# Layer norms of seven stages moved into the stages' own programs

## The chip, the cores and the metric

The kernel runs on 1 core of one Trainium2 chip. The metric is the device time of one execution in microseconds; before the change its median is 5543.31 us over 3 runs (5541.22 to 5543.95). Lower is better.

## The reference, cut to what matters

The reference sends a residual x of 2048 rows and 128 columns, float32, through eight sublayers. Each but the third adds f(layernorm(x)) to x; the third (a recurrence) has a norm of another kind, inside.

```python
def _layernorm(x, axis=-1, eps=1e-05):
    m = jnp.mean(x, axis=axis, keepdims=True)
    v = jnp.var(x, axis=axis, keepdims=True)
    return (x - m) / jnp.sqrt(v + eps)
```

The sublayers f in order, with the names that the kernel's tiles carry: linear attention (lin); a mixture of 15 routed experts, top 3, and 2 shared blocks, which also adds its own input (moe3); the recurrence (rec); a local transformer of 6 layers, 16 heads, window 32 (l1f); causal attention with a null key (null); a mixture of 8 experts, top 2 (moe2); causal attention with a ghost term in the softmax's sum (ghost); a local transformer of 2 layers, 8 heads, window 64 (l3f).

## The kernel before, in words

The five engines and the DMA queue of SP each have a program written out by hand, with semaphores between them. `Core` holds what lives across stages: the residual X (16 tiles of 128 rows by 128 columns), H (the normed residual, same layout), HT (H transposed, 128 by 2048) and an identity. A `Stage` opens tiles and semaphores; inside it one `nc.Block()` holds the engines' programs. At the end of the block all engines meet (line 113 for the norm's), and when the stage is left its semaphores are cleared and all engines meet again (line 58).

Seven of the eight sublayers are two stages one after another: `layer_norm` and the sublayer proper. In `layer_norm` VectorE takes 16 statistics (line 117), 16 aggregations (L120), adds eps (L122); ScalarE takes the root (L133); VectorE the reciprocal (L124) and 16 instructions that write H (L127); TensorE transposes each H tile as it comes (L143) into four PSUM banks, and ScalarE copies each filled bank to HT (L136). SP and GpSimd have nothing to do in it. The next stage begins behind the two meetings of the engines: SP issues the loads of that stage's weights and constants (lin L191 to L194, moe3 L343 to L348, l1f and l3f L988 to L995, null L1957 to L1969, moe2 L2406 and L2408, ghost L1663 to L1666), and the engines wait for a count of landed loads, on the last of all the small loads.

What then comes first in each stage: lin projects on TensorE (L203) while ScalarE computes a sigmoid and an exponential for a gate (L234, L236; each needs its function table loaded) and then squares each projected tile (L241). moe3 and moe2 begin with narrow gate matmuls (L367, L2432); moe3 also adds H to X on GpSimd (L360). Both cast constants to bfloat16 on VectorE (L487, L488; L2503, L2504). l1f and l3f clear buffers on GpSimd (L1005, L1007), cast a mask and the identity (L1490, L1491) and transpose H on TensorE themselves (L1046); they do not read the HT that the norm wrote but use its memory for their own. null projects and rotates (L2182, L2292, L2293; additions on GpSimd, L2019) and sets a PSUM bank to zero on VectorE at its start (L2280). ghost adds a bias row to X on GpSimd (L1674), casts the mask and the identity on VectorE (L1839, L1840), and TensorE's keys and queries (L1697, L1701) wait for both casts.

The recurrence is left as it is. It has its own norm inside its program (statistics L741), beside its loads (L625, L627); its 1320 steps go round ScalarE (L727), TensorE (L678) and VectorE (L769).

Of the kernel before, what the change touches and what calls it, by code (L numbers as in the profile page):

```python
# [12 lines left out]
ALU = mybir.AluOpType  # L13
ACT = mybir.ActivationFunctionType
# [85 lines left out]
def layer_norm(core, name, eps=1e-5):  # L100

    nc, X, H, HT = core.nc, core.X, core.H, core.HT
    with Stage(core, name) as s:
        stats = s.sb("stats", [P, TILES, 6])
        moments = s.sb("moments", [P, TILES, 2])
        variance = s.sb("variance", [P, TILES])
        deviation = s.sb("deviation", [P, TILES])
        rstd = s.sb("rstd", [P, TILES])
        turned = [s.ps(f"turned{c}", [P, BANK]) for c in range(CHUNKS)]
        stats_ready, moments_ready = s.sem("stats_ready"), s.sem("moments_ready")  # L110
        variance_ready, deviation_ready = s.sem("variance_ready"), s.sem("deviation_ready")
        rstd_ready, h_ready, turned_ready = s.sem("rstd_ready"), s.sem("h_ready"), s.sem("turned_ready")
        with nc.Block() as block:
            @block.vector
            def _(dve):
                for t in range(TILES):
                    dve.bn_stats(stats[:, t, :], X[:, t, :]).then_inc(stats_ready, 1)
                for t in range(TILES):
                    dve.wait_ge(stats_ready, t + 1)
                    dve.bn_aggr(moments[:, t, :], stats[:, t, :]).then_inc(moments_ready, 1)  # L120
                dve.wait_ge(moments_ready, TILES)
                dve.tensor_scalar(variance[:, :], moments[:, :, 1], eps, None, ALU.add).then_inc(variance_ready, 1)  # L122
                dve.wait_ge(deviation_ready, 1)
                dve.reciprocal(rstd[:, :], deviation[:, :]).then_inc(rstd_ready, 1)  # L124
                dve.wait_ge(rstd_ready, 1)
                for t in range(TILES):
                    dve.tensor_scalar(H[:, t, :], X[:, t, :], moments[:, t, 0:1], rstd[:, t:t + 1],  # L127
                                      ALU.subtract, ALU.mult).then_inc(h_ready, 1)

            @block.scalar  # L130
            def _(act):
                act.wait_ge(variance_ready, 1)
                act.activation(deviation[:, :], variance[:, :], ACT.Sqrt).then_inc(deviation_ready, 1)  # L133
                for c in range(CHUNKS):
                    act.wait_ge(turned_ready, c + 1)
                    act.copy(HT[:, c * BANK:(c + 1) * BANK], turned[c][:, :])  # L136

            @block.tensor
            def _(pe):
                for t in range(TILES):  # L140
                    pe.wait_ge(h_ready, t + 1)
                    c, k = t // PER_BANK, t % PER_BANK
                    turn = pe.transpose(turned[c][:, k * P:(k + 1) * P], H[:, t, :], core.ident[:, :])  # L143
                    if k == PER_BANK - 1:
                        turn.then_inc(turned_ready, 1)

def linear_attention(core):  # L150
# [7 lines left out]
    with Stage(core, "lin") as s:  # L158
# [9 lines left out]
        norm = s.sb("norm", [P, TILES, 2 * HEADS])  # L168
# [16 lines left out]
                                                       s.sem("update_ready"), s.sem("added"))  # L185
        q4 = qkv[:, :, 0:D].rearrange("p t (h e) -> p t h e", h=HEADS)
        k4 = qkv[:, :, D:2 * D].rearrange("p t (h e) -> p t h e", h=HEADS)
        with nc.Block() as block:
# [43 lines left out]
            def _(act):  # L232
                act.wait_ge(loaded, 4 * DMA)
# [10 lines left out]
                act.activation(norm[:, :, :], norm2[:, :, :], ACT.Sqrt).then_inc(norm_ready, 1)  # L244
# [7 lines left out]
            def _(dve):  # L252
                for t in range(TILES):
# [4 lines left out]
                dve.tensor_scalar(norm[:, :, :], norm[:, :, :], 1e-12, None, ALU.max).then_inc(floor_ready, 1)  # L258
                dve.wait_ge(floor_ready, 1)
                dve.reciprocal(rnorm[:, :, :], norm[:, :, :]).then_inc(rnorm_ready, 1)  # L260
# [29 lines left out]
def mixture_top3(core):  # L290
# [9 lines left out]
    with Stage(core, "moe3") as s:  # L300
# [28 lines left out]
        yT_ready, back_ready, skipped, added = s.sem("yT_ready"), s.sem("back_ready"), s.sem("skipped"), s.sem("added")  # L329
        w1 = [pack[k][:, 0:FF].rearrange("p (f m) -> p f m", m=P) for k in range(SLOTS)]  # L330
# [8 lines left out]
        with nc.Block() as block:  # L339
# [18 lines left out]
            @block.gpsimd  # L358
            def _(pool):
                pool.tensor_tensor(X[:, :, :], X[:, :, :], H[:, :, :], ALU.add).then_inc(skipped, 1)  # L360

            @block.tensor
            def _(pe):
                pe.sem_inc(pair_done, 1)
                pe.wait_ge(small_loaded, 6 * DMA)
# [2346 lines left out]
```

## Time and profile before

| | |
|---|---|
| median of 3 runs | 5543.31 us |
| profiled execution, its own time | 5536.21 us |
| its span in the profile | 5534.4 us |
| mean granted TensorE clock | 0.957 |
| busy share of the span: TensorE, VectorE, ScalarE, GpSimd | 86%, 64%, 58%, 27% |
| instructions | 141016 |

A busy share is an average over eight stages that have different limits. Times in the rows below are counted in microseconds from the span's start. In the timeline, consecutive instructions of a line are merged (x16), and the length is then that of the whole run of them; the bracket gives the idle time of the engine before and what ended it.

### The profile page before, as it was taken

To read this page: it belongs to the slowest core of one execution; us is meant where nothing else is said; L and a number is where in the kernel's file an instruction comes from. 1 tells how busy PE (TensorE), PEld (TensorE's weight loads), DVE (VectorE), ACT (ScalarE), POOL (GpSimd) and SP (SyncE) were. 2 spreads that over 40 slices of the span, in tenths; PEclk is the share of its full clock that TensorE was granted. 3 is DMA by queue.
4 is the path that set the end of the run, shared out by engine and by line. 5 is a ranking of instruction groups with operands and counts; after the bars stand their busy time and mean duration, and the time that the engine had idled before them with its cause. 6 is when DMAs were issued, how large, how long until landed. Compare 5 with 4: busy or idle time off the path is not lost. (4 is left out here: it accounts for less than half of the span.)

```text
span 5534.4 us, 141016 instructions
## 1 busy us (share of the span) xinstructions
PE 4746.4 (86%) x55006; PEld 2931.1 (53%) x55006; DVE 3514.5 (64%) x7381; ACT 3184.6 (58%) x6362; POOL 1470.6 (27%) x1064
## 2 busy tenths in 40 slices
PE   6999999688898888978889668867999999996787
PEld 3349999556565555646556412224444444444554
DVE  4349999677574766747567477743655565554554
ACT  3348888556565655656556446652655555554554
POOL 0010000165463655646456200100000000003442
PEclk8999999899999999999999889978999999998999
DMA  0000000022121221212212100000000000002221
GB/s 23 15 20 0 0 0 0 36 55 68 52 61 52 64 74 44 61 52 66 65 51 61 58 21 19 13 13 7 3 3 3 3 3 3 3 1 62 68 57 48
DMA packets 100488, 181.59 MB, mean 33 GB/s; under 512 B 22401, under 2 KB 30032, under 8 KB 98757
## 3 DMA queue, kind: packets, MB, share of 16 engines
q1 hardware_dynamic: 100164, 176.95, 11.5%
q8 instruction: 244, 4.00, 0.3%
q14 instruction: 80, 0.65, 0.0%
HBM read 46.45 MB, written 4.19 MB: 9 GB/s over the span
## 5 line engine op out<-in xcount | busy, mean ns | idle before, releaser
L1076 PE MATMUL l1f_bank<-l1f_pack_a,l1f_x_tile 128*128 128x512 f32 x1152 | 602.3, 638 | 71.8 <-DVE l1f_turned_qk L967 38.0
L678 PE MATMUL rec_bank<-rec_state,rec_a 128*128 128x128 f32 x5280 | 619.8, 277 | 17.7 <-issue 9.6
L678 PEld LDWEIGHTS rec_bank<-rec_state,rec_a 128*128 128x128 f32 x5280 | 600.0, 192 | 35.0 <-ACT rec_state L727 18.1
L727 ACT ACTIVATE rec_state<-rec_inner 128x256 f32<-128x256 f32 x1320 | 529.4, 418 | 109.9 <-DVE rec_inner L769 85.1
L1780 ACT COPY ghost_probsT<-ghost_bank 128x512 f32<-128x512 f32 (+1 forms) x584 | 320.5, 556 | 434.4 <-PE ghost_bank L1730 432.4
L769 DVE TENSOR_TENSOR rec_inner<-rec_bank,rec_drive 128x256 f32<-128x256 f32 x1320 | 534.6, 421 | 42.1 <-PE rec_bank L678 23.3
L1812 DVE TENSOR_SCALAR_CACHE_REDUCE ghost_probs<-ghost_bank 128x512 f32<-128x512 f32 (+3 forms) x624 | 359.6, 616 | 242.3 <-PE ghost_bank L1721 242.3
L972 POOL TENSOR_TENSOR l1f_turned_qk<-l1f_turned_qk,l1f_rnorm 128x1024 f32<-128x1024 f32 x192 | 366.9, 1912 | 277.0 <-DVE l1f_turned_qk L967 209.6
L2249 ACT ACTIVATE null_probsT<-null_bank 128x512 f32<-128x512 f32 (+3 forms) x640 | 307.4, 533 | 191.7 <-PE null_bank L2133 184.3
L1730 PEld LDWEIGHTS ghost_bank<-ident,ghost_probs 128*128 128x128 f32 x2160 | 229.2, 141 | 321.6 <-issue 248.2
L1730 PE MATMUL ghost_bank<-ident,ghost_probs 128*128 128x128 f32 x2160 | 356.5, 287 | 43.8 <-DVE ghost_probs L1829 43.8
L2308 DVE TENSOR_REDUCE null_tops<-null_bank 128x2 f32<-128x1024 f32 (+1 forms) x320 | 323.7, 1056 | 64.1 <-PE null_bank L2093 62.6
L1076 PEld LDWEIGHTS l1f_bank<-l1f_pack_a,l1f_x_tile 128*128 128x128 f32 x1152 | 198.6, 198 | 274.1 <-issue 111.4
L1742 PE MATMUL ghost_bank<-ghost_probsT,ghost_v 128*64 128x256 f32 (+1 forms) x2304 | 342.4, 389 | 0.6 <-DVE ghost_oT L1832 0.6
L1435 DVE TENSOR_REDUCE l1f_norm<-l1f_squares 128x8 f32<-128x512 f32 x384 | 252.5, 678 | 128.7 <-ACT l1f_squares L1314 114.4
L1721 PE MATMUL ghost_bank<-ghost_kT,ghost_qT 64*128 64x512 f32 (+3 forms) x1280 | 322.4, 580 | 10.1 <-issue 10.1
L960 POOL TENSOR_TENSOR l1f_turned_qk<-l1f_raw,l1f_turn 128x1024 f32<-128x1024 f32 x96 | 226.2, 2356 | 362.7 <-ACT l1f_raw L1318 342.5
L1005 POOL MEMSET l3f_kT<- 128x768 f32 x2 | 1.4, 738 | 1148.1 <-POOLq L58 1148.1
L1786 ACT ACTIVATE ghost_probs<-ghost_probs,ghost_bias 128x256 f32<-128x256 f32 (+14 forms) x240 | 300.9, 1256 | 0.8 <-DVE ghost_bias L1817 0.5
L1314 ACT ACTIVATE l1f_squares<-l1f_bank 128x512 f32<-128x512 f32 x384 | 235.5, 613 | 92.2 <-PE l1f_bank L1076 91.4
L1095 PE MATMUL l1f_bank<-ident,l1f_turned_qk 128*128 128x128 f32 x1536 | 204.3, 276 | 83.4 <-ACT l1f_oT L1351 62.2
L1335 ACT ACTIVATE l1f_lognorm<-l1f_norm 128x32 f32<-128x32 f32 x96 | 22.1, 230 | 411.9 <-DVE l1f_norm L1486 411.9
(420 smaller groups left out, 9503.7 us busy)
## 6 DMA issues: line engine op xcount, KB each, us to landing
l1f_v_window<-l1f_v SPq DMA_DIRECT2D x576, 128.0 KB, 2.3
l1f_v_window<-l1f_v SPq DMA_DIRECT2D x384, 64.0 KB, 2.0
l1f_pack_a<-in_l1f_pack_a SPq DMA_DIRECT2D x6, 2176.0 KB, 8.4
l3f_v_window<-l3f_v SPq DMA_DIRECT2D x64, 192.0 KB, 2.8
l3f_v_window<-l3f_v SPq DMA_DIRECT2D x64, 128.0 KB, 2.4
moe_pack<-in_l_pack SPq DMA_DIRECT2D x17, 257.0 KB, 2.7
l3f_v_window<-l3f_v SPq DMA_DIRECT2D x64, 64.0 KB, 2.0
l1f_pack_f<-in_l1f_pack_f SPq DMA_DIRECT2D x6, 601.0 KB, 3.9
```

The costliest lines, as they stand in the source:

```text
L678: mm = pe.matmul(bank[g][:, k * CUTS:(k + 1) * CUTS], a[:, j, :], left, start=(k == 0), stop=(k == GB - 1), skip_group_check=True)
L727: act.activation(group(state, g)[:, :, l, 1:], inner[g][:, :, :], ACT.Tanh).then_inc(state_ready[g], 1)
L769: dve.tensor_tensor(inner[g][:, :, :], bank[g][:, 0:GB * CUTS].rearrange("p (b c) -> p b c", c=CUTS), group(drive, g)[:, :, l, :], ALU.add ...
L972: return eng.tensor_tensor(x, x, rnorm[:, h0:h0 + HEADS].unsqueeze(2).to_broadcast([P, HEADS, HEAD]), ALU.mult)
L1076: return pe.matmul(bank[:, to, :], x_tile[b][:, :], w_qkv[:, at + c * BANK:at + (c + 1) * BANK], start=True, stop=True)
L1721: pe.matmul(bank[:, s_slot(what, p, i, j, par), 0:keys], qT[head(par), i * P:(i + 1) * P], kT[head(par), j * BANK:j * BANK + keys], start= ...
L1730: mm = pe.transpose(bank[:, t_slot(what, p, i, j), (n - begin) * P:(n - begin + 1) * P], probs_of(i)[:, n % 2, n // 2 * P:(n // 2 + 1) * P ...
L1742: mm = pe.matmul(by_tile(bank[head(par), OUT, skip * P:2 * P]), v[:, j, head(par)], probsT[:, 2 * i % KEPT + skip:2 * i % KEPT + 2, j, par ...
L1780: act.copy(probsT[:, i % KEPT].rearrange("p k h m -> p (k h) m")[:, begin:stop, :], by_tile(bank[:, t_slot(what, p, i, j), 0:(stop - begin ...
L1812: dve.tensor_scalar(probs_of(i)[:, par, j * BANK:j * BANK + keys], bank[:, s_slot(what, p, i, j, par), 0:keys], SCALE, HUGE, ALU.mult, ALU ...
L2249: act.activation(probsT[:, i % NB, par, begin:BANK], bank[:, KEYS + j % 3, begin:BANK], ACT.Exp, scale=SCALE).then_inc(exp_ready, 1)
L2308: dve.tensor_reduce(tops[:, p % 2, t, :, b], bank[:, at:at + 2, 0:keys], AX.X, ALU.max).then_inc(ring_free, 1)
```

## The change

`layer_norm` as a stage is gone. A class `Norm` makes the same tiles and semaphores (and one semaphore more, for HT) inside the sublayer's stage, and its four methods are called in the programs of VectorE, ScalarE and TensorE. The PSUM banks for the transposes are some of the stage's own. New waits order what was ordered by the engines' meeting. In the local transformers only the H part is called; the transposes into HT are left out.

```diff
-def layer_norm(core, name, eps=1e-5):
-    ...
+class Norm:
+    def __init__(self, s, core, eps=1e-5):
+        ...
+    def on_vector(self, dve):
+        X, H = self.core.X, self.core.H
+        for t in range(TILES):
+            dve.bn_stats(self.stats[:, t, :], X[:, t, :]).then_inc(self.stats_ready, 1)
+        for t in range(TILES):
+            dve.wait_ge(self.stats_ready, t + 1)
+            dve.bn_aggr(self.moments[:, t, :], self.stats[:, t, :]).then_inc(self.moments_ready, 1)
+        dve.wait_ge(self.moments_ready, TILES)
+        dve.tensor_scalar(self.variance[:, :], self.moments[:, :, 1], self.eps, None, ALU.add).then_inc(self.variance_ready, 1)
+        dve.wait_ge(self.deviation_ready, 1)
+        dve.reciprocal(self.rstd[:, :], self.deviation[:, :]).then_inc(self.rstd_ready, 1)
+        dve.wait_ge(self.rstd_ready, 1)
+        for t in range(TILES):
+            dve.tensor_scalar(H[:, t, :], X[:, t, :], self.moments[:, t, 0:1], self.rstd[:, t:t + 1],
+                              ALU.subtract, ALU.mult).then_inc(self.h_ready, 1)
+
+    def root(self, act):
+        act.wait_ge(self.variance_ready, 1)
+        act.activation(self.deviation[:, :], self.variance[:, :], ACT.Sqrt).then_inc(self.deviation_ready, 1)
+
+    def turn(self, pe, banks):
+        for t in range(TILES):
+            pe.wait_ge(self.h_ready, t + 1)
+            c, k = t // PER_BANK, t % PER_BANK
+            turn = pe.transpose(banks[c][:, k * P:(k + 1) * P], self.core.H[:, t, :], self.core.ident[:, :])
+            if k == PER_BANK - 1:
+                turn.then_inc(self.turned_ready, 1)
+
+    def keep(self, act, banks):
+        for c in range(CHUNKS):
+            act.wait_ge(self.turned_ready, c + 1)
+            act.copy(self.core.HT[:, c * BANK:(c + 1) * BANK], banks[c][:, :]).then_inc(self.HT_ready, 1)
@@ linear_attention, the same pattern in moe3, null, moe2 and ghost @@
+        norm = Norm(s, core)
+        banks = [proj[0], proj[1], turned[0], turned[1]]
             def _(pe):
+                norm.turn(pe, banks)
                 pe.wait_ge(loaded, 4 * DMA)
+                pe.wait_ge(norm.HT_ready, CHUNKS)
             def _(act):
+                norm.root(act)
+                norm.keep(act, banks)
                 act.wait_ge(loaded, 4 * DMA)
             def _(dve):
+                norm.on_vector(dve)
                 for t in range(TILES):
                     dve.wait_ge(squares_ready, t + 1)
@@ mixture_top3, GpSimd @@
+                pool.wait_ge(norm.h_ready, TILES)
                 pool.tensor_tensor(X[:, :, :], X[:, :, :], H[:, :, :], ALU.add).then_inc(skipped, 1)
@@ local_transformer @@
                 for c in range(2):
+                    pe.wait_ge(norm.h_ready, PER_BANK * (c + 1))
                     turn_z(c, OUT + c)
+                pe.wait_ge(norm.h_ready, TILES)
                 with pe.Fori(0, LAYERS) as l:
...
+                norm.root(act)
                 act.wait_ge(constants, 3 * DMA)
             def _(dve):
+                norm.on_vector(dve)
...
@@ ghost_attention @@
                 pool.wait_ge(loaded, 4 * DMA)
+                pool.wait_ge(norm.h_ready, TILES)
                 pool.tensor_tensor(X[:, :, :], X[:, :, :], wo_b[:, :].unsqueeze(1).to_broadcast([P, TILES, D]),
...
+                norm.on_vector(dve)
                 dve.wait_ge(loaded, 4 * DMA)
                 dve.tensor_copy(mask[:, :], mask32[:, :]).then_inc(cast, 1)
                 dve.tensor_copy(ident16[:, :], core.ident[:, :]).then_inc(cast, 1)
@@ null_attention @@
                 for n in range(2 * CHUNKS):
                     which, c = n % 2, n // 2
+                    pe.wait_ge(norm.HT_ready, c + 1)
...
             def _(dve):
-                dve.memset(bank[:, OUT, :], 0.0).then_inc(out_zeroed, 1)
+                norm.on_vector(dve)
                 dve.wait_ge(loaded, LOADS * DMA)
...
                 dve.wait_ge(cleared, 3)
+                dve.wait_ge(norm.HT_ready, CHUNKS)
+                dve.memset(bank[:, OUT, :], 0.0).then_inc(out_zeroed, 1)
@@ build @@
-        lambda core: (layer_norm(core, "n0"), linear_attention(core)),
+        lambda core: linear_attention(core),
...
```

In the local transformers VectorE's program begins with the norm, and the counts that it raises for others at its start (among them the one that lets SP issue the load of pack_f, L995) now come behind it.

## Rows read from the trace of the kernel before

**Rows 1.** Timeline, norm n6 and head of ghost: start, length, engine, line, what, [idle<-releaser]

```profile
3857.32 3.19 DVE L117 BATCH_NORM_STATS2 n_stats<-X 128x6 f32<-128x128 f32 x16 [0.81 <-PEq L58]
...
3862.36 4.19 DVE L127 TENSOR_SCALAR H<-X,n_moments,n_rstd 128x128 f32<-128x128 f32 x16
...
3866.97 0.59 ACT L136 COPY HT<-n_turned 128x512 f32<-128x512 f32 x1 [0.29 <-PE n_turned L143]
3868.22 0.33 SPq L1663 DMA_DIRECT2D ghost_pack<-in_l3a_pack  x1
...
3873.86 0.23 DVE L1839 CAST ghost_mask<-ghost_mask 128x128 bf16<-128x128 f32 x1 [7.31 <-DMA ghost_wo<-in_l3a_wo]
3873.90 4.53 POOL L1674 TENSOR_TENSOR X<-X,ghost_wo_b 128x2048 f32<-128x2048 f32 x1 [174.00 <-DMA ghost_wo<-in_l3a_wo]
3874.00 4.52 DVE L1840 CAST ghost_ident<-ident 128x128 bf16<-128x128 f32 x1
...
3878.61 2.05 PE L1697 MATMUL ghost_bank<-HT,ghost_pack 128*128 128x512 f32 x2 [11.69 <-DVE ghost_ident L1840]
```

**Rows 2.** Timeline, head of the recurrence

```profile
379.12 3.19 DVE L741 BATCH_NORM_STATS2 rec_stats<-X 128x6 f32<-128x128 f32 x16 [0.87 <-PEq L58]
```

**Rows 3.** Timeline, end of norm n1 and head of moe3

```profile
71.51 0.59 ACT L136 COPY HT<-n_turned 128x512 f32<-128x512 f32 x1 [0.29 <-PE n_turned L143]
...
79.42 7.01 PE L367 MATMUL moe_up<-moe_gw,HT 128*128 128x15 f32 x32 [7.95 <-DMA moe_pick<-in_l_pick]
```

**Rows 4.** Timeline, end of norm n5 and head of moe2

```profile
3721.26 0.59 ACT L136 COPY HT<-n_turned 128x512 f32<-128x512 f32 x1 [0.44 <-PE n_turned L143]
...
3732.61 6.99 PE L2432 MATMUL moe_bank<-moe_rw,HT 128*128 128x8 f32 x32 [11.39 <-DMA moe_ew<-in_l_ew]
```

**Rows 5.** Timeline, start of norm n3 and head of l1f

```profile
1068.38 1.28 ACT L133 ACT_TABLE_LOAD   x1 [17.48 <-PEq L58]
...
1079.34 0.33 SPq L988 DMA_DIRECT2D l1f_tables<-in_l1f_tables  x1
...
1089.22 0.23 DVE L1490 CAST l1f_masks<-l1f_masks 128x128 bf16<-128x128 f32 x1 [11.58 <-DMA l1f_masks<-in_l1f_masks]
```

**Rows 6.** Timeline, end of norm n0 and head of lin

```profile
18.21 0.59 ACT L136 COPY HT<-n_turned 128x512 f32<-128x512 f32 x1 [0.44 <-PE n_turned L143]
...
23.51 0.20 ACT L234 ACTIVATE lin_gate<-lin_const 128x1 f32<-128x1 f32 x1 [2.74 <-DMA lin_same_head<-in_l_same_head]
...
25.21 0.38 ACT L241 ACTIVATE lin_squares<-lin_proj 128x256 f32<-128x256 f32 x1
```

**Rows 7.** Timeline, start of norm n4 and head of null

```profile
3125.35 1.28 ACT L133 ACT_TABLE_LOAD   x1 [5.15 <-PEq L58]
...
3136.45 0.35 SPq L1957 DMA_DIRECT2D null_w<-in_l2a_w  x1
...
3148.63 3.78 PE L2182 MATMUL null_bank<-HT,null_w 128*128 128x512 f32 x4 [13.49 <-DMA null_ident<-in_ident]
```

**Rows 8.** Timeline, start of norm n7 and head of l3f

```profile
5015.44 1.28 ACT L133 ACT_TABLE_LOAD   x1 [10.46 <-PEq L58]
...
5026.53 0.33 SPq L988 DMA_DIRECT2D l3f_tables<-in_l3f_tables  x1
```

**Rows 9.** Timeline, null: VectorE's result and GpSimd's start on it

```profile
3153.13 0.68 DVE L2293 TENSOR_TENSOR null_probsT<-null_bank,null_tables 128x512 f32<-128x512 f32 x1
...
3153.89 1.27 POOL L2019 TENSOR_TENSOR null_probsT<-null_probsT 128x512 f32<-128x512 f32 x1 [14.82 <-DVE null_probsT L2293]
```

**Rows 10.** Windows: stretch, busy time by engine, granted clock, DMA; n1's transposes, moe3's gate

```profile
69.30:71.50 2.20, 2.17 (x10) 1.32 (x8) 1.79 (x7) 1.17 (x2) 0.00 (x0) 0.69 0.00 0
...
83.00:86.40 3.40, 3.40 (x17) 3.32 (x16) 0.00 (x0) 0.00 (x0) 0.00 (x0) 0.50 0.00 0
```

**Rows 11.** Instructions that read HT: ns shortest/median/longest, first and last start

```profile
L1697 PE MATMUL ghost_bank<-HT,ghost_pack x64: 592/595/1193, 3878.6 to 4863.1; 128*128 128x512 f32 x64
```

**Rows 12.** Page, costliest groups: count, busy us, mean ns, idle before and its releaser

```profile
L727 ACT ACTIVATE rec_state<-rec_inner 128x256 f32<-128x256 f32 x1320 | 529.4, 418 | 109.9 <-DVE rec_inner L769 85.1
```

More of the change, by code:

```diff
@@ L97, in _ @@
                 sp.wait_ge(stored, DMA)
-def layer_norm(core, name, eps=1e-5):
[L102 to L145, printed above, removed]
@@ L167, in linear_attention @@
         norm2 = s.sb("norm2", [P, TILES, 2 * HEADS])
-        norm = s.sb("norm", [P, TILES, 2 * HEADS])
+        length = s.sb("length", [P, TILES, 2 * HEADS])
         rnorm = s.sb("rnorm", [P, TILES, 2 * HEADS])
@@ L243, in _ @@
                 act.wait_ge(norm2_ready, TILES)
-                act.activation(norm[:, :, :], norm2[:, :, :], ACT.Sqrt).then_inc(norm_ready, 1)
+                act.activation(length[:, :, :], norm2[:, :, :], ACT.Sqrt).then_inc(norm_ready, 1)
                 for c in range(CHUNKS):
@@ L329, in mixture_top3 @@
         yT_ready, back_ready, skipped, added = s.sem("yT_ready"), s.sem("back_ready"), s.sem("skipped"), s.sem("added")
+        norm = Norm(s, core)
         w1 = [pack[k][:, 0:FF].rearrange("p (f m) -> p f m", m=P) for k in range(SLOTS)]
@@ L364, in _ @@
                 pe.sem_inc(pair_done, 1)
+                norm.turn(pe, down)
                 pe.wait_ge(small_loaded, 6 * DMA)
+                pe.wait_ge(norm.HT_ready, CHUNKS)
                 for t in range(TILES):
@@ L448, in gelu_pair @@
                                        bias=b1[slot][:, f:f + 1]).then_inc(hidden_ready, 1)
+                norm.root(act)
+                norm.keep(act, down)
                 act.wait_ge(gate_step, 2)
@@ L901, in local_transformer @@
         biased, z_added = s.sem("biased"), s.sem("z_added")
+        norm = Norm(s, core)
         w_qkv = pack_a[:, 0:3 * INNER]
@@ L1380, in step @@
                         raw_out(n0, t, KC, QKC)
+                norm.root(act)
                 act.wait_ge(constants, 3 * DMA)
@@ L1644, in ghost_attention @@
         probs_ready, o_ready, oT_ready = s.sem("probs_ready"), s.sem("o_ready"), s.sem("oT_ready")
+        norm = Norm(s, core)
+        banks = [bank[:, c, :] for c in range(CHUNKS)]
         wq, wk, wv, bv = (pack[:, k * D:(k + 1) * D] for k in range(4))
@@ L1754, in run @@
                                 mm.then_inc(s_ready, 1)
+                norm.turn(pe, banks)
+                pe.wait_ge(norm.HT_ready, CHUNKS)
                 pe.wait_ge(loaded, 4 * DMA)
@@ L1787, in run @@
                                                accum_out=total[:, i % 2, j:j + 1]).then_inc(exp_ready, 1)
+                norm.root(act)
+                norm.keep(act, banks)
                 run(0, 0, EARLY)
@@ L1931, in null_attention @@
                                                                      s.sem("allT_ready"), s.sem("y_ready"), s.sem("added"))
+        norm = Norm(s, core)
+        banks = [bank[:, 4 + c, :] for c in range(CHUNKS)]
         LOADS = 10
@@ L2174, in y_chunk @@
                     mm.then_inc(y_ready, 1)
+                norm.turn(pe, banks)
                 pe.wait_ge(loaded, LOADS * DMA)
@@ L2219, in third @@
                     act.copy(split[:, n % SPLITS, 2, :], left[:, n % 2, :]).then_inc(part_ready[2], 1)
+                norm.root(act)
+                norm.keep(act, banks)
                 act.wait_ge(cleared, 2)
@@ L2279, in _ @@
             def _(dve):
-                dve.memset(bank[:, OUT, :], 0.0).then_inc(out_zeroed, 1)
+                norm.on_vector(dve)
                 dve.wait_ge(loaded, LOADS * DMA)
@@ L2395, in mixture_top2 @@
         hidden_ready, weighted_ready, lowered, added = s.sem("hidden_ready"), s.sem("weighted_ready"), s.sem("lowered"), s.sem("added")
+        norm = Norm(s, core)
+        banks = [bank[:, 4 + c, :] for c in range(CHUNKS)]
         SHARED_UNITS = CHUNKS * SHARED_BLOCKS
@@ L2428, in lower_unit @@
                     mm.then_inc(lowered, 1)
+                norm.turn(pe, banks)
                 pe.wait_ge(loaded, LOADS * DMA)
+                pe.wait_ge(norm.HT_ready, CHUNKS)
                 for t in range(TILES):
@@ L2466, in activate @@
                     act.activation(hidden[:, k, :], bank[:, 2 * k, :], function).then_inc(hidden_ready, 1)
+                norm.root(act)
+                norm.keep(act, banks)
                 act.wait_ge(scored, 1)
@@ L2481, in _ @@
             def _(dve):
+                norm.on_vector(dve)
                 done = [0]
@@ L2547, in build @@
     sublayers = [
-        lambda core: (layer_norm(core, "n0"), linear_attention(core)),
-        lambda core: (layer_norm(core, "n1"), mixture_top3(core)),
+        lambda core: linear_attention(core),
+        lambda core: mixture_top3(core),
         recurrence,
-        lambda core: (layer_norm(core, "n3"), local_transformer(core, "l1f", 6, 16, 32)),
-        lambda core: (layer_norm(core, "n4"), null_attention(core)),
-        lambda core: (layer_norm(core, "n5"), mixture_top2(core)),
-        lambda core: (layer_norm(core, "n6"), ghost_attention(core)),
-        lambda core: (layer_norm(core, "n7"), local_transformer(core, "l3f", 2, 8, 64)),
+        lambda core: local_transformer(core, "l1f", 6, 16, 32),
+        lambda core: null_attention(core),
+        lambda core: mixture_top2(core),
+        lambda core: ghost_attention(core),
+        lambda core: local_transformer(core, "l3f", 2, 8, 64),
     ]
```

11 lines of the change are left out of this document (9 added, 2 removed).

## The prediction

> **What bounds the kernel now.** I read the timeline around each of the seven layer norms first, then the granted clock there, then the page for the loops. The page's busy shares say nothing about this change: it touches about 20 us at the head of each of seven stages, and there the engines wait in turn. What the reader is to see is one chain per stage: norm, barrier, weight loads, first work, each starting when the one ahead has ended.
>
> In the ghost stage [rows 1] VectorE begins the statistics at 3857.32; H is complete at 3862.36 + 4.19 = 3866.55, HT at 3866.97 + 0.59 = 3867.56. Only then, 0.66 us later and past the norm's barriers, SP issues the stage's first load (3868.22). The loads have landed at 3873.86, 5.64 us after that, when two casts on VectorE and the bias addition on GpSimd are released together. The cast of the identity, as wide as the mask's of 0.23 us, stands until GpSimd is done (3874.00 + 4.52 = 3878.52), and TensorE begins at 3878.61. So a stage pays norm + 0.66 + loads + first use, and the norm itself takes 9.2 us to H and 10.2 to HT in each of the seven.
>
> **The change, part by part.** The norm's instructions stay what they are; the norm's own two barriers go, and the loads that SP issues (4 in lin, 9 in moe3, 5 in l1f and l3f, 12 in null, 9 in moe2, 5 in ghost before its per-pair ones) move in front of the norm. A stage then begins at the later of norm and loads. That loads and norm can run side by side is shown by the recurrence, which has its norm inside the stage already: its statistics, beside seven loads and the memsets of GpSimd, take the same 3.19 us [rows 2] as those in [rows 1].
>
> *Where the norm ends last (lin, moe3, moe2).* moe3: HT is complete at 71.51 + 0.59 = 72.10, and the gate matmuls begin at 79.42 [rows 3]; with the loads landed they follow the HT by some 0.05 us: 7.3 us gained. moe2: 3721.26 + 0.59 = 3721.85 against 3732.61 [rows 4]: 10.7. In lin ScalarE is late next. Its two table loads for the gate were half hidden: the first lay in the wait for the loads; now it comes behind the last copy of HT. The copy ends at 18.80; + 1.28 for the table (the price of one stands in [rows 5], ScalarE's load ahead of the norm's root) and the same 1.70 from the gate's sigmoid to the first squares (25.21 - 23.51) gives 21.78 instead of 25.21 [rows 6]: 3.4, not the 4.7 that TensorE alone would gain. In moe3 and moe2 the moved table load lies beside 7 us of gate matmuls.
>
> *Where the loads end last (l1f, null, l3f).* These load a table of 2 MB. l1f: from the first issue at 1079.34 to the first cast at 1089.22 are 9.88 us, against 9.2 to H; so all moves ahead by the distance from the norm's start to SP's first issue, 1079.34 - 1068.38 = 11.0 [rows 5]. null: its loads take 3148.63 - 3136.45 = 12.18 against 10.3 for HT; 3136.45 - 3125.35 = 11.1 [rows 7]. l3f: 5026.53 - 5015.44 = 11.1 [rows 8]. In l1f and l3f the sixteen transposes and four copies into HT are dropped too; they were on the chain for only 1.0 us, which is inside these sums. There SP's load of pack_f waits for a count that VectorE now raises behind the norm; it and the windows of v queued behind it are first needed after projections that this does not delay, so I cost it at nothing (and some bandwidth for the tables is freed, up to half a us). In null the memset of the output bank moves from the stage's first instant to behind the rotary steps, with a new wait for HT; behind it stand the maxima, which wait for stacked queries that come through DRAM anyway; cover gone, it would be half a us.
>
> *ghost, the open place.* The bias addition on GpSimd now waits for H alone, and the two casts follow the last H instruction on VectorE: the same three instructions meet again. On GpSimd the lag behind a VectorE result is 0.08 us (3153.13 + 0.68 to 3153.89 [rows 9]), so it begins at about 3866.63. On VectorE instructions of this kind follow each other at 4.19/16 = 0.26 us, the mask's cast then starts at about 3866.21 + 0.26 = 3866.47 and the identity's 0.14 later as in [rows 1], at 3866.61. That is 0.02 ahead of GpSimd, less than I can resolve, and a satisfied wait for the loads stands between. Behind GpSimd: 3866.63 + 4.53 + 0.09 + 0.09 = 3871.34, a gain of 3878.61 - 3871.34 = 7.3. Ahead of it: TensorE begins at HT, 3867.6, a gain of 11.0. I take 7.3, as the meeting before went that way with 0.10 between them, and keep both ends. (The Trainium skill, SBUF — State Buffer, Who interferes with whom, says that of a cast in a two-port mode and a GpSimd instruction the one that issues first holds the shared port pair to its end and the other fully blocks. The 4.52 us agree. By it the order of issue decides, so the change would keep the block or lose it whole, and either end above is possible.) In moe3 the addition of H on GpSimd meets two casts as well, but the next thing that VectorE has to do there waits 7 us for the gate matmuls, longer than the 4.5 of a block: nothing.
>
> *Exits.* Eight more semaphores are cleared at each stage's end. The whole exit of a norm, with seven, took 0.66, so the bounds are 0 and 4.6 over seven stages; each clears a range at once, so near the low end: -0.4.
>
> *TensorE's clock.* Through the transposes the granted clock is 0.50 (1.2 GHz) and rises at their end in some norms (0.69 over 69.30 to 71.50), after which it falls again in the wait for loads; during the gate matmuls it stays at 0.50 [rows 10]. A matmul of 512 columns takes 592 ns at the higher level and up to 1193 at the lower [rows 11]. Now work follows the transposes at once in lin, moe3 and moe2. Lower bound 0: the clock behaves as before. Upper bound: the 7.0 us of gate matmuls in two stages at half, 7, and as much again for what was cold behind them and in lin: 14. That narrow matmuls never raised the clock in 7 us speaks for the low end: +2.
>
> Sum: 3.4 + 7.3 + 11.0 + 11.1 + 10.7 + 7.3 + 11.1 = 61.9; - 0.4 + 2.0 = 63.5 us. The profiled execution took 5536.21 with a span of 5534.4, so its like would span 5470.9. The median of the runs is 7.1 above it; the saving is taken off the median: 5543.3 - 63.5 = 5479.8.
>
> **The rivals.**
> A, ghost's cast gets in first: 3.7 more, and as TensorE then goes from transposes straight into the 512-column products, 1 to 2 us of clock: 5474.6. For it: 0.02 us; against it: the order before.
> B, the clock stays up through the gate matmuls of moe3 and moe2 and in lin: 8 to 12 more, 5470. For it: the rise at the end of the transposes [rows 10]; against it: only in some norms, and the narrow matmuls.
> C, the loads gain nothing, since they land late when issued early, or something holds SP: only exits remain, 7 x 0.66 + 2 x 1.0 = 6.6, giving 5536.7, no change. Against it: the recurrence's statistics and loads side by side [rows 2].
> D, slower: the code of every stage moves, and a loop that takes its instructions a little late loses at each turn. The recurrence is the place: 1320 steps on ScalarE, each handing over to VectorE and TensorE [rows 12], so a price of 0.05 us at a step is 66 us and eats the gain; above that the kernel is slower, at 0.06 by 16, 5559. For it: that chain has no slack in which a late instruction hides. Against it: none of these instructions is changed, and waits there end with the engine ahead, not with instruction fetch.
>
> **How the numbers follow.** Forecast 0.47, A 0.32, B 0.12, C 0.04, D 0.05. The likeliest gives 5479.8. The range 5467 to 5488 takes in A and B at the low end; at the high end the clock's 2 us missing, dearer exits, and one load-bound stage gaining half of its 11. About 0.2 per cent, 11 us, is what a measurement can tell: C counts as no change with half of its chance or a little more, its rest as faster. Faster 0.93, same 0.03, slower 0.04 (a little of D stays within 0.2 per cent).
>
> **What would show it.** First use of each stage counted from the norm's first instruction: lin's squares 13.4 us after the statistics begin, the gate matmuls 10.3 (moe3) and 10.4 (moe2), null's products 12.2, the casts of l1f 9.9, ghost's keys 14.0 if blocked and 10.3 if not. The identity's cast in ghost lasting 4.5 or 0.2 us tells the forecast from A; a granted clock above 0.50 in the gate matmuls is B; loads landing later than before after their issue are C; a changed pace of ScalarE's recurrence steps is D. The forecast is wrong if the sum over the seven heads is not what the span loses.

## The result and the profile after

The changed kernel takes 5476.3 us, the median of four runs (5471.4 to 5489.5), beside 5543.6 for the kernel before on the same chip: a ratio of 0.9886 (95% interval 0.9872 to 0.9900), 67 us faster. The forecast was 5479.8. The profiled execution took 5479.0, with a span of 5477.2, and is 57.2 us shorter in span than that of before. So the steps are held against 57.2, not against the 67 of the medians: the profiled execution of before lay 7 us under its median, that of after 3 above. One execution of the changed kernel, beside the last pair of runs below, took 7834 us at a granted clock of 0.61; it is left out of every figure.

Timeline of the changed kernel at the heads of the seven stages (start, length, engine, line, what, [idle before <- what ended it]):

```profile
21.66 0.37 ACT L244 ACTIVATE lin_squares<-lin_proj 128x256 f32<-128x256 f32 x1
...
66.06 1.14 DVE L498 CAST moe_pick<-moe_pick 45x1920 bf16<-45x1920 f32 x1
66.23 5.48 POOL L366 TENSOR_TENSOR X<-X,H 128x2048 f32<-128x2048 f32 x1 [65.28 <-DVE H L125]
...
67.44 4.56 PE L375 MATMUL moe_up<-moe_gw,HT 128*128 128x15 f32 x32 [0.77 <-ACT HT L143]
...
1054.87 3.19 DVE L115 BATCH_NORM_STATS2 l1f_norm_stats<-X 128x6 f32<-128x128 f32 x16 [1.33 <-PEq L58]
...
1064.75 0.23 DVE L1506 CAST l1f_masks<-l1f_masks 128x128 bf16<-128x128 f32 x1 [0.66 <-DMA l1f_masks<-in_l1f_masks]
...
3123.19 1.98 PE L2210 MATMUL null_bank<-HT,null_w 128*128 128x512 f32 x4 [0.87 <-DMA null_ident<-in_ident]
...
3690.86 6.97 PE L2468 MATMUL moe_bank<-moe_rw,HT 128*128 128x8 f32 x32 [0.77 <-ACT HT L143]
...
3824.92 0.22 DVE L1863 CAST ghost_mask<-ghost_mask 128x128 bf16<-128x128 f32 x1
3825.05 0.22 DVE L1864 CAST ghost_ident<-ident 128x128 bf16<-128x128 f32 x1
3825.15 4.52 POOL L1693 TENSOR_TENSOR X<-X,ghost_wo_b 128x2048 f32<-128x2048 f32 x1 [156.36 <-DVE H L125]
...
3826.06 0.70 PE L1716 MATMUL ghost_bank<-HT,ghost_pack 128*128 128x512 f32 x1 [0.68 <-ACT HT L143]
...
4976.19 0.26 DVE L1506 CAST l3f_masks<-l3f_masks 128x192 bf16<-128x192 f32 x1 [0.94 <-DMA l3f_masks<-in_l3f_masks]
```

Read it against the groups of before. TensorE in moe3, moe2 and ghost now waits for ScalarE's last copy of HT where it waited for a DMA or for a cast [rows 1, 3, 4]. l1f, null and l3f still wait for their loads, but for 0.7 to 0.9 us [rows 5, 7]. A stage's head is the time from the norm's first instruction to the first use, in us:

| stage | before | after | gained | forecast |
|---|---|---|---|---|
| lin, squares | 16.79 | 13.32 | 3.5 | 3.4 |
| moe3, gate | 17.57 | 10.52 | 7.1 | 7.3 |
| l1f, casts | 20.81 | 9.88 | 10.9 | 11.0 |
| null, products | 23.25 | 10.50 | 12.8 | 11.1 |
| moe2, gate | 21.15 | 10.53 | 10.6 | 10.7 |
| ghost, keys | 21.29 | 10.29 | 11.0 | 7.3 |
| l3f, casts | 20.55 | 10.16 | 10.4 | 11.1 |
| sum | | | 66.2 | 61.9 |

The span lost 57.2. So 9.0 us were given back behind the heads: l1f 11.8, ghost 3.1, l3f 2.6, the recurrence 0.8 and moe2 0.2 lost, null 5.7, moe3 2.4 and lin 1.4 gained. Ghost's and null's are no more than one program varies by: in a repeat of the changed kernel (below) the part behind ghost's head was 5.1 us shorter than here, and 1.9 shorter than in the kernel before; null's was 4.5 longer than here.

TensorE's granted clock was higher behind three heads in this execution, as the windows show (columns as in [rows 10]; the granted clock is the third last, 1.00 for 2.4 GHz and 0.50 for 1.2 GHz). moe3's gate and ghost's first products in the changed kernel:

```profile
67.40:72.10 4.70, 4.56 (x32) 4.48 (x32) 0.06 (x1) 1.20 (x1) 4.31 (x1) 0.79 0.00 0
...
3826.00:3834.00 8.00, 7.94 (x27) 3.75 (x28) 1.60 (x10) 5.18 (x8) 3.67 (x1) 1.00 0.00 1
```

ghost's and null's first products, in the kernel before:

```profile
3878.60:3886.60 8.00, 7.99 (x18) 3.63 (x19) 0.66 (x5) 3.09 (x5) 0.00 (x0) 0.70 0.01 2
...
3148.60:3160.00 11.40, 11.37 (x34) 6.20 (x35) 4.07 (x7) 1.97 (x4) 4.55 (x4) 0.81 0.04 8
```

and null's in the changed one:

```profile
3123.20:3134.60 11.40, 11.40 (x44) 6.54 (x44) 6.16 (x9) 3.06 (x6) 6.43 (x5) 1.00 0.07 11
```

moe3's gate keeps a mean of 0.79 where it had 0.50, and takes 4.56 us instead of 7.01 [rows 3]; moe2's stayed at 6.97. In null TensorE comes straight from the norm's transposes and does 44 products where it did 34 in the same 11.4 us.

Only ghost's is steady. moe3's gate in the repeat of the same program, at a clock of 0.50 again:

```profile
67.25 6.98 PE L375 MATMUL moe_up<-moe_gw,HT 128*128 128x15 f32 x32 [0.77 <-ACT HT L143]
```

In the ten profiles with the norms moved (this one and nine below) the gate takes 4.5 to 5.2 us in five and 6.98 in five; null's first products run at 1.00 in two and at 0.84 to 0.87 in eight; ghost's run at 1.00 in eight, and there the time from its first keys to those of the next pair of heads is 113.7 us, against 115.3 to 116.0 in the four profiles (two with the norm unmoved) at 0.70 to 0.79.

**Where l1f lost 11.8 us.** The adds of a tile (VectorE, H from l1f_bank) give a layer a mark per tile. In the inner loop the marks lie 16.2 to 16.3 us apart in both kernels. (Below, l1f's body is the time from its cast of the identity to the first instruction of the next norm.) The loss lies in the unrolled steps around it: the last tile's mark comes 9.77 us after the one before it in all six layers of before, and 11.5 to 12.2 in all six of after. TensorE in layer 1 behind the first of these two marks, before:

```profile
1721.39 0.19 PE L1175 MATMUL l1f_bank<-l1f_masks,l1f_ident 128*128 128x64 bf16 x1 [0.47 <-DVE H L1475]
1721.51 1.48 PE L1179 MATMUL l1f_bank<-l1f_v_window,l1f_probsT 64*32 64x64 f32 x128
1722.92 0.66 PE L1046 MATMUL l1f_bank<-ident,H 128*128 128x128 f32 x4
1723.42 1.88 PE L1073 MATMUL l1f_bank<-l1f_squares,l1f_mean_of 128*128 128x512 f32 x4
```

and after:

```profile
1699.79 0.19 PE L1187 MATMUL l1f_bank<-l1f_masks,l1f_ident 128*128 128x64 bf16 x1 [0.47 <-DVE H L1491]
1699.91 1.48 PE L1191 MATMUL l1f_bank<-l1f_v_window,l1f_probsT 64*32 64x64 f32 x128
1701.32 0.44 PE L1058 MATMUL l1f_bank<-ident,H 128*128 128x128 f32 x2
1703.30 0.38 PE L1058 MATMUL l1f_bank<-ident,H 128*128 128x128 f32 x2 [1.54 <-issue]
1703.52 1.88 PE L1085 MATMUL l1f_bank<-l1f_squares,l1f_mean_of 128*128 128x512 f32 x4
```

Four transposes that ran as one piece (x4) are cut in two (x2, x2). Between them no semaphore is waited for; the row says "issue", and 1.54 us pass. TensorE's waits of this kind in l1f (total us, times, longest), of before:

```profile
PE l1f_bank L1076 <- issue: 13.6, 5, 2.9
...
PE l1f_bank L1088 <- issue: 10.9, 12, 1.4
...
PE l1f_bank L1179 <- issue: 3.3, 9, 0.4
```

and of after:

```profile
PE l1f_bank L1088 <- issue: 13.7, 5, 2.8
...
PE l1f_bank L1100 <- issue: 13.6, 13, 1.6
...
PE l1f_bank L1058 <- issue: 10.2, 6, 1.9
...
PE l1f_bank L1191 <- issue: 1.4, 4, 0.5
```

27.8 us against 38.9, so 11.1 of the 11.8 that the body lost; 10.2 are the six stops between the transposes, one per layer. The other stops are there in both kernels, but elsewhere in the code. Before, they cut the score products (L1088) at the 106th and the 92nd; after (L1100), at the 127th and the 113th. That is 21 products later, and with two instructions to a product (weights and matmul) 42 instructions; and l1f's TensorE code lies 42 instructions earlier in the changed program, since the norms' stages and barriers ahead of it are gone. So the stops have not moved in the program: the code has moved under them. They lie a multiple of 256 instructions apart in both kernels, though not every multiple has a stop: in TensorE's records there are 256 from the stop at 1688.50 to that at 1693.17 before, and after 1024 from the one at 1673.45 to the one shown at 1703.30, with none between. In the 4 us around this stop one packet moves on the queue of instructions (DMA queues of the changed kernel, 1700 to 1704: packets, MB, share):

```profile
q8 instruction: 1, 0.02, 1.7%
```

The Trainium skill (Runtime: NRT & Kernel Launch, Instruction fetch mechanics) says that instructions are refilled in blocks of 16 KiB, 256 instructions each, and that crossing into the next is mostly hidden. The distance and the packet agree; for TensorE in these unrolled steps the measurement decides: where a crossing shows, it costs up to 1.9 us. That the stop is a wait for instructions is inferred: such packets also move where TensorE does not stop (two between 1717 and 1725 in the kernel before). What the experiments vary is the place of the code.

### The profile page after: what moved, and what is told of

The parts are those of the page before. It is cut to its first block and busy times, and to the rows that moved or that the text cites. A ratio compares the mean times of both kernels' runs of the same rounds, so it can differ in the third digit from the quotient of the medians.

```text
span 5477.2 us, 140788 instructions
## 1 busy us (share of the span) xinstructions
PE 4737.8 (87%) x54974; PEld 2926.6 (53%) x54974; DVE 3507.2 (64%) x7381; ACT 3178.3 (58%) x6354; POOL 1472.2 (27%) x1064
## 5 line engine op out<-in xcount | busy, mean ns | idle before, releaser
L1088 PE MATMUL l1f_bank<-l1f_pack_a,l1f_x_tile 128*128 128x512 f32 x1152 | 604.1, 639 | 70.5 <-DVE l1f_turned_qk L979 35.2
L1088 PEld LDWEIGHTS l1f_bank<-l1f_pack_a,l1f_x_tile 128*128 128x128 f32 x1152 | 199.0, 198 | 274.8 <-issue 111.5
```

The costliest lines, as they stand in the source:

```text
L1088: return pe.matmul(bank[:, to, :], x_tile[b][:, :], w_qkv[:, at + c * BANK:at + (c + 1) * BANK], start=True, stop=True)
```

## The experiments

The theory to be tested is that l1f's loss is the place of its code. The rivals are chance, and the moved norm itself.

**The changed kernel again.**

> The changed kernel once more, nothing edited. Theory (placement): in the first profile the six layers of l1f lost 11.8 us against the kernel before, all in code after the inner loop, where TensorE stands 1.5 to 1.9 us between the second and the third of four transposes (L1058) though it waits for no semaphore; the row is 'PE l1f_bank L1058 <- issue: 10.2, 6, 1.9'. Such stops stand at every 256th TensorE instruction of the program, so they are fixed by where the code lies and come again: six stops at L1058 of 1.3 to 2.0 us, last tile's add 11.3 to 12.4 us after the one before it in all six layers (9.77 in the kernel before), l1f from its first projection on 2044 to 2051 us. Rival (chance): the stops are one execution's bad luck, and this profile has them elsewhere or in fewer than half of the layers, l1f nearer to 2036. Time 5471 to 5490 us by both.

Measured: 5476.0 us (5470.6 to 5486.1), ratio 0.9894 (0.9875 to 0.9913). The six stops are there again, and the last tiles take 11.2 to 11.8:

```profile
PE l1f_bank L1058 <- issue: 8.8, 6, 1.9
```

l1f's body was 2042.0, so its size varies by some us, but the stops are not chance.

**The code put back where it was.** `stand_still` counts up a semaphore that nobody waits for.

```
+                stand_still(s, pe, {'l1f': 42, 'l3f': 35}.get(name, 0))   # TensorE, start of the stage
+                stand_still(s, pe, 4)                                      # ghost, ahead of norm.turn
```

> The changed kernel with TensorE instructions added that only count up a semaphore nobody waits for: 42 ahead of l1f's norm, 4 ahead of ghost's, 35 ahead of l3f's, while TensorE has nothing to do there. With them the TensorE code of the three stages lies where it lay in the kernel before. Theory (placement): no stop at the four transposes, last tile 9.8 us after the one before it in the six layers, l1f's TensorE 'issue' waits 28 us instead of 39, l1f's body back from 2048 to 2036 (2033 to 2040), ghost and l3f 2 to 3 us each shorter; heads as in the changed kernel; time 10 to 17 us under the changed kernel, 5460 to 5466. Rival (the moved norms themselves disturb the stages, by the phase of their loads or of the clock): bodies as in the changed kernel, time 5471 to 5490, and the added 2 us of TensorE instructions hidden behind the norm.

Measured: 5468.0 us (5461.3 to 5470.9), 8 under the unedited kernel beside it. No stop between the transposes, those between the score products at the 106th and the 92nd again, last tiles 9.77 in all six layers, l1f's body 2037.9. TensorE in layer 1 of this kernel; the transposes run as x4 again:

```profile
1693.48 1.48 PE L1199 MATMUL l1f_bank<-l1f_v_window,l1f_probsT 64*32 64x64 f32 x128
1694.89 0.66 PE L1066 MATMUL l1f_bank<-ident,H 128*128 128x128 f32 x4
```

For ghost and l3f the theory fell: their code lay as before too, and ghost took 1152.1 (1145.2 in the repeat), l3f 0.6 more. Their 2 to 3 us are not explained by the place. A pair of heads in ghost takes some 141 or some 143 us, now one and now the other, in executions of one and the same code.

**The kernel before, its code put where the change puts it.**

```
+                stand_still(s, pe, {"n3": 107}.get(name, 0))     # norm stage, TensorE
+                stand_still(s, pe, {"l1f": 107}.get(name, 0))    # l1f, TensorE
```

> The kernel before with 214 such counting instructions on TensorE, 107 in the norm stage ahead of l1f and 107 at the start of l1f, where TensorE waits about 10 us for the norm and for the constants. l1f's TensorE code then lies as it does in the changed kernel, apart from a whole multiple of 256 instructions. Theory (placement): the kernel before gets the stop at the four transposes of 1.5 to 1.9 us in each of six layers, last tiles 11.5 us, l1f's body 2045 to 2050 instead of 2036, time 8 to 14 us over the kernel before: 5551 to 5558. Rival (it is the moved norm, not the place): l1f's body 2036, time within 3 us of 5543. The instructions themselves, at the 0.05 us of a semaphore row, take about 5 us in either place and should be hidden; if not, up to 10 us come on top outside l1f's body.

Measured: 5566.4 us, 31 over the kernel before. I had the price of the counting wrong. TensorE in this kernel:

```profile
1080.80 3.65 PE L151 MATMUL n_turned<-ident,H 128*128 128x128 f32 x16 [18.03 <-issue]
1102.68 1.94 PE L1055 MATMUL l1f_bank<-ident,H 128*128 128x128 f32 x8 [18.23 <-issue]
```

The 107 of the norm's stage start between 1064.5 and 1080.7, so 16.2 us, 0.15 each (the idle time in the rows holds the engines' meeting too), and neither norm nor loads hide that: 9.2 us come on top ahead of l1f's casts (30.1 instead of 20.9) and 11.3 between the casts and the first tile. What remains is the answer. The rest of l1f's body is 2057.2 - 11.3 = 2045.9 against 2036.0, the last tiles take 11.3 to 12.2, and the stops at the transposes are there, 28.2 - 18.2 = 10.0 us in six:

```profile
PE l1f_bank L1055 <- issue: 28.2, 7, 18.2
```

No norm was moved in l1f here, and it lost the same 10 us.

**Only l1f's norm left unmoved.**

```
-        lambda core: local_transformer(core, "l1f", 6, 16, 32),
+        lambda core: (layer_norm(core, "n3"), local_transformer_apart(core, "l1f", 6, 16, 32)),  # both as before
```

> The changed kernel with l1f alone as it was before: its norm a stage of its own with its barriers, its loads behind it; the six other norms stay moved. By the heads alone this costs 11.0 us: first cast 20.8 us after the norm's first instruction instead of 9.9. Theory (placement): the norm's own stage puts the TensorE code of l1f 36 instructions further on, where the 256th instruction falls into the attention products and no longer between the four transposes, so the stops of 10 us go; l1f's body is 2034 to 2040 instead of 2042 to 2048, the stage as a whole 2055 to 2061, and the time 5473 to 5482, within a few us of the changed kernel. Rival (the stops have nothing to do with it): body 2042 to 2048, stage 2063 to 2069, time 5484 to 5490.

Measured: 5477.6 us (5476.9 to 5486.9), ratio 0.9878 (0.9861 to 0.9894) to the kernel before beside it. (The changed kernel was not run beside this one, nor beside the third place, ghost and the first with both edits; so ratios are compared.) The head is 21.2 to the cast of the identity, 11.2 longer, as the forecast priced it. There are no stops at the transposes, and those between the score products come three products later than in the kernel before, as six instructions fewer ahead of them ask. The body is 2037.2 and the stage 2058.4, where the changed kernel's profiles have 2052 to 2059. The part of the change that the forecast put at 11.0 brought that in its head, and at this place of the code it is worth nothing.

**A third place.**

```
+                stand_still(s, pe, 30)        # lin; the same in moe3; 46 in l1f
```

> The changed kernel with 106 counting instructions on TensorE, 30 ahead of lin's norm, 30 ahead of moe3's and 46 ahead of l1f's, where TensorE waits 10 us and more; a third placement of l1f's code. Theory (placement): the stops move with the 256th instruction. In the last tile it now falls among the products with the probabilities (where 0 to 0.5 us were seen) and no longer between the transposes, so the last tiles take 9.8 us; after the first tile of a layer and after the inner loop it falls at the 74th and the 60th of the score products instead of the 106th and 92nd, with 0.7 to 1.5 us as there. l1f's body 2034 to 2041, time 5464 to 5470. At 0.153 us each (107 of them took 16.4 us in the padded kernel before) the 46 take 7.0 us, hidden in the 9.9 to the constants; the 30 take 4.6, hidden. Rival (any added instructions help or hurt by chance): body anywhere, the last tiles still 11.2 us or more.

Measured: 5486.5 us (5478.5 to 5493.3), 10 over the changed kernel's microseconds; but the ratio, 0.9883 (0.9865 to 0.9902), is no other than the changed kernel's. In l1f the last tiles went as the theory has it: 9.8, body 2037.5. The stops expected at the 74th and the 60th score product did not come: none stands there, and six are in other transposes of the tile ahead (10.0 us). But the code of all stages behind moved too, and in the profiled execution, the slowest of the four, ghost took 1162.4, 12 more:

```profile
PE ghost_bank L1750 <- issue: 17.4, 6, 3.3
```

These stops were 9 to 11 us in the eleven other profiles, and every pair of heads takes 143.1 to 145.9 us here. It is one execution, and the stops account for half of the 12: that what one stage wins by its place the next may lose is likely by this, and not shown.

| l1f's TensorE code, instructions against before | kernels | last tiles | l1f's body, us |
|---|---|---|---|
| same | before; put back; both edits, twice | 9.8 | 2036.0; 2037.9; 2040.4, 2033.4 |
| 42 earlier | changed, five profiles (two with edits in other stages); before with 214 | 11.2 to 12.4 | 2047.8, 2042.0, 2047.2, 2049.0, 2046.0; 2045.9 |
| 6 earlier | l1f unmoved | 9.8 | 2037.2 |
| 64 later | third place | 9.8 | 2037.5 |

The waits ended by "issue" on TensorE in l1f (without the counting) sum to 25 to 29 us in the six profiles whose last tiles take 9.8, and to 36 to 39 in the six others.

**Ghost, with GpSimd first.** This is the step of the forecast that missed.

```
                 dve.wait_ge(loaded, 4 * DMA)
+                for t in range(2):
+                    dve.bn_stats(norm.stats[:, t, :], core.ident[:, :])
                 dve.tensor_copy(mask[:, :], mask32[:, :]).then_inc(cast, 1)
```

> The changed kernel with two idle statistics instructions of VectorE (0.2 us each, their result unused) ahead of ghost's two casts. In the changed kernel the mask's cast starts 9.15 us after the norm's first instruction and the identity's ends before GpSimd's bias addition starts at 9.38, so nothing is blocked and the keys come at 10.29. Now GpSimd should start first. Theory (whichever issues first holds the other off to its end, the forecast's case): one cast lasts about 4.5 us instead of 0.2 or starts behind GpSimd's end at 13.9, the keys come at 14.0 to 14.3, ghost is 3.7 to 4.0 us longer, and perhaps 1 to 2 more where TensorE stands still between the norm's transposes and the keys. Rival (the shared use costs little here; what blocked in the kernel before was something else): casts of 0.2 to 0.5 us at 9.5 to 9.8, keys at 10.3 to 10.5, ghost as long as before within 0.5.

Measured in one execution (5488.4 us): keys 14.35 us after the norm's first instruction instead of 10.29, 4.1 later. Timeline:

```profile
3829.08 0.48 DVE L1864 BATCH_NORM_STATS2 ghost_norm_stats<-ident 128x6 f32<-128x128 f32 x2
3829.31 4.49 POOL L1693 TENSOR_TENSOR X<-X,ghost_wo_b 128x2048 f32<-128x2048 f32 x1 [155.39 <-DVE H L125]
3829.48 4.41 DVE L1865 CAST ghost_mask<-ghost_mask 128x128 bf16<-128x128 f32 x1
...
3833.81 0.21 DVE L1866 CAST ghost_ident<-ident 128x128 bf16<-128x128 f32 x1
```

Behind GpSimd the first cast takes 4.41 us, ahead of it 0.22: the forecast's price was right, and the order decides.

**lin's gate earlier.**

```
                 norm.root(act)
-                norm.keep(act, banks)
                 act.wait_ge(loaded, 4 * DMA)
                 act.activation(gate[:, :], const[:, :], ACT.Sigmoid).then_inc(gate_ready, 1)
...
+                norm.keep(act, banks)
```

> The changed kernel with ScalarE's two gate operations of lin (sigmoid and exp, each behind a table load) put between the norm's square root and its four copies, instead of behind the copies. In the changed kernel the copies end at 18.73, and the first square comes at 21.66, behind table load, sigmoid, table load and exp of 2.9 us. Theory (the table loads are the end of lin's head): they now run from 13.1 to 16.0 while VectorE writes H, the last copy still ends at 18.7 as it follows TensorE's last turn at 18.1, and the first square comes at 19.2 after the first product of 0.9 us: lin 2.4 to 2.7 us shorter. Rival (the first copy, now at 16.0 instead of 15.06, holds up what follows): the last copy ends after 19.5 and under 1.5 us are gained. The same 2.5 us against 5476 are within the spread of the times, so lin's own rows decide.

Measured: lin's first square 11.3 us after the norm's first instruction instead of 13.2 to 13.3. ScalarE in this kernel:

```profile
13.10 1.28 ACT L236 ACT_TABLE_LOAD   x1
...
15.91 0.20 ACT L238 ACTIVATE lin_power<-lin_gate 128x1 f32<-128x1 f32 x1
16.14 1.07 ACT L143 COPY HT<-lin_proj 128x512 f32<-128x512 f32 x2
...
18.04 0.58 ACT L143 COPY HT<-lin_turned 128x512 f32<-128x512 f32 x1 [0.31 <-PE lin_turned L136]
19.69 0.38 ACT L244 ACTIVATE lin_squares<-lin_proj 128x256 f32<-128x256 f32 x1 [1.07 <-PE lin_proj L204]
```

The last copy ends where it did. The gain is 1.9, not 2.4, since a square follows the last copy by 1.07 us. The time, 5469.8 (5462.5 to 5474.3), is under the unedited kernel's by more than that, within the spread of either. It is nearly as low as with l1f's code put back, though l1f's body here is 2047.2: 6 or 8 us between two sets of runs show no cause by themselves, the rows do.

**Both edits.**

> The changed kernel with the two edits that gained: 42 counting instructions on TensorE ahead of l1f's norm (its code lies as in the kernel before), and lin's two gate operations between the norm's square root and its copies. Theory (the two gains are independent and add up): 8 to 10 from l1f and 1.9 from lin under the changed kernel's 5476: 5464 to 5467, l1f's last tiles 9.8 us, lin's first square at 19.7. Rival (what the one stop gives back is lost at another, so that the placement gains nothing in the mean): 5472 to 5476.

Measured: 5470.4 us (5463.9 to 5475.7), ratio 0.9862 (0.9846 to 0.9879). It was then run once more, beside the changed kernel.

> The changed kernel, unedited, beside the next one on the same chip, for a direct comparison: ratio to the kernel before 0.988 to 0.990 as in its two earlier comparisons; l1f's body 2042 to 2049 as in the four profiles with this placement, six stops at the transposes (L1058).

> The changed kernel with 42 counting instructions ahead of l1f's norm and with lin's gate operations ahead of the norm's copies, once more. Theory (both gains are real and lasting): 8 to 10 us under the changed kernel beside it, ratio to the kernel before 0.986 to 0.9875, l1f's body 2036 to 2041 without a stop at the transposes, lin's first square 11.3 to 12.2 us after the norm's first instruction instead of 13.2. Rival (the difference seen was that of two sets of four runs): within 3 us of the changed kernel.

Measured: the changed kernel 5475.1 us (three executions), ratio 0.9877 (0.9857 to 0.9897), stops of 9.8 us at the transposes; with both edits 5459.5 us (5454.1 to 5475.2), ratio 0.9862 (0.9839 to 0.9884), none. That is the lowest median here, but the intervals overlap. By profile it owes 6 to 13 us to l1f's body (2040.4 and 2033.4, where the five profiles at the changed kernel's place mean 2046.4) and 0.5 to lin: its first square came at 12.2 in both profiles, 1.1 earlier, but the stage took 48.1 us instead of 48.6. With the lin edit alone it took 46.6; why it took longer here stays open.

## Why the prediction was right, and where not

The time was right: 67 us against 63.5, inside the range (rival A's 5474.6 is nearer to it than the forecast's 5479.8). What the forecast had set as its own test failed: the seven heads gained 66.2 us and the span of the profiles 57.2.

- *Norm ends last (lin, moe3, moe2).* Right: 3.5, 7.1, 10.6 for 3.4, 7.3, 10.7. ScalarE's second table load stands at the end of lin's head as forecast; moving it gained 1.9.
- *Loads end last (l1f, null, l3f).* Right in l1f, 10.9 for 11.0. Null's term was mis-sized by 1.7: its loads took 12.2 us in the trace of before; with the norm moved the products came after 10.4 to 12.5 in ten profiles, after 10.5 in that of the changed kernel. l3f gained 10.4 for 11.1.
- *Ghost.* This step missed; rival A (0.32) is what happened. Both casts ran in 0.22 us and the head gained 11.0 instead of 7.3. The forecast set GpSimd 0.02 us behind the identity's cast and then let the meeting of before decide [rows 1]. In the trace GpSimd starts 0.10 behind that cast and 0.23 behind the mask's: the 0.08 us of lag [rows 9] was short (here it is 0.15 behind the last H), and a meeting under another release says nothing about this one. The sentence on the Trainium skill (SBUF — State Buffer, Who interferes with whom: the first to issue holds the shared ports) held in both orders, 0.22 and 4.41 us. In moe3, where the cast came first, GpSimd's addition took 5.48 instead of 4.5.
- *TensorE's clock.* The +2.0 is borne out by ghost, which the term did not name: some 2 us, in rival A's account, in eight of ten profiles. In the places that it named a gain is not shown. moe3's gate was 2.4 shorter in this execution, but what the stage has of that is open: behind the gate's start it took 297.3 us here and, with the gate at 0.50, in the repeat, 295.5 to 295.7 in three other profiles with a faster gate, and 297.4 in the padded kernel before, whose norms are not moved (299.7 in the profile of before). moe2's gate stayed at 0.50. In lin nothing was to be had: its products ran at 1.00 in both kernels, and so did n0's transposes, where the forecast read 0.50 for all norms. So rival B came in one of three places, and there in some executions.
- *null behind its head.* The forecast had no term for it. It gained 2.1 in its first products here (0.3 to 0.7 in the eight profiles at 0.84 to 0.87), lost 2.6 further on, and gained 6.2 in its last stretch, where eight products with v take 1.04 us that took 1.90; that stretch takes 48.3 us in six of the ten profiles and some 54 in four, as in both kernels with the norms unmoved.
- *Exits.* Borne out, by the idle time of VectorE ahead of the next statistics: behind six of the seven changed stages it rose by 0.05 to 0.07 us (behind lin from 0.85 to 0.91, behind moe3 from 0.87 to 0.92), 0.4 in all; l3f's exit ends the program.
- *What had no term.* l1f's body, 10 us in the mean of the five profiles at the changed kernel's place. Rival D had the kind of mechanism, an engine held up because its code moved, but put it into the recurrence, whose pace did not change (690.1 against 689.3 us). Its place was unrolled code beside a loop, and its price a sixth of D's. The miss at ghost and the miss at l1f have opposite signs; that the time came out so near owes something to that.

Open: why the stops vary at the same instruction (1.25 to 1.9 us at the transposes in three profiles of the changed kernel), why ghost's pairs vary by 2 us between executions of the same code, and why null's last stretch takes 48 or 54 us. The place was varied for TensorE alone; whether ScalarE's and VectorE's code has such places was not tried.

## What to carry to other kernels

When loads and a norm are laid side by side, price each stage's head by its own later one: five of seven such terms held to 0.7 us here, and the two that did not were an order of issue and a load time taken from one execution. An edit also moves all code behind it: after any change look for waits ended by "issue" in unrolled code, compare them line by line with the kernel before, and try a few idle instructions on that engine, in a place where it waits, before a gain or a loss of 0.2% is put down to the edit. Undoing one part in isolation can mislead for the same reason. A clock read in one profile may not come again: moe3's gate had two in one program.

## What the runs showed of the hardware

- In l1f TensorE's stops lie multiples of 256 instructions apart in unrolled code, not at every multiple: up to 1.9 us between instructions that wait for nothing. At the first projections of a new layer, where its loop begins again, it stops for up to 3.1 us, whatever the place. Inside the inner loop no stop was seen.
- An instruction on TensorE that only counts up a semaphore took 0.15 us each in a row of 107 (its own record shows 0.05).
- A cast on VectorE and an addition on GpSimd that meet are decided by 0.1 to 0.2 us: 0.22 us for the cast that comes first, 4.41 or 4.52 for the one behind.
